# A graph attention layer on one core: low products one step later, last h in other banks, last store by ScalarE

**Profiler page.** How to read it: one execution, slowest core, us unless ns; L and a number is a source line. 1 busy time by engine, 2 the same in 40 slices (tenths; PEclk the granted TensorE clock), 3 DMA queues, 4 the chain that set the end, 5 groups by cost and what they waited for, 6 DMA issues and landing times.

```text
span 1496.0 us, 25761 instructions
## 1 busy us (share of the span) xinstructions
PE 1476.8 (99%) x6603; PEld 1223.5 (82%) x6603; DVE 1414.0 (95%) x1950; ACT 1364.6 (91%) x1899; POOL 1309.0 (88%) x568
## 2 busy tenths in 40 slices
PE   7999999999999999999999999999999999999998
PEld 5878888888888888888888888888888888888887
DVE  7879999999999999999999999999999999999996
ACT  7979989899989998899988998899988999889985
POOL 2569988899988999899998999889998999989995
PEclk9999999999999999999999999999999999999999
DMA  9367666565855577555765558555775557655682
GB/s 322 125 253 257 237 246 249 201 206 198 211 197 196 198 209 211 189 199 207 199 205 203 200 198 214 190 196 198 208 210 195 200 206 198 208 186 198 200 218 88
DMA packets 119581, 307.83 MB, mean 206 GB/s; under 512 B 34144, under 2 KB 52832, under 8 KB 119408
## 3 DMA queue, kind: packets, MB, share of 16 engines
q1 hardware_dynamic: 90384, 299.91, 57.7%
q0 software_dynamic: 29152, 7.37, 5.8%
HBM read 290.46 MB, written 25.20 MB: 211 GB/s over the span
## 4 chain that ended last, share of the span: by engine, by line
PE 97%; DVE 1%; DMA 1%; ACT 0%; POOL 0%; issue 0%; DVEq 0%
PE psum L1107 31%; PE psum L1101 31%; PE psum L1103 31%; PE psum L1035 3%; PE psum L1025 1%; DMA x_sb<-x 1%; DVE stats L652 0%; PE psum L1057 0%; POOL p_lo L418 0%; ACT psum L539 0%; PE psum L1081 0%; PE psum L1165 0%; DVE ring L788 0%; DVE ring L926 0%; DVE ring L707 0%
## 5 line engine op out<-in xcount | busy, mean ns | idle before, releaser
L418 POOL TENSOR_TENSOR p_lo<-ring,p_hi 128x1024 fp32r<-128x1024 f32 x512 | 1246.9, 2489 | 123.9 <-ACT p_hi L561 114.2
L1101 PE MATMUL psum<-p_hi,node_hi 128*128 128x512 f32 x2048 | 797.8, 390 | 2.9 <-DVE ring L747 2.3
L1103 PE MATMUL psum<-p_hi,node_lo 128*128 128x512 f32 x2048 | 796.8, 389 | 0.0
L539 ACT ACTIVATE psum<-r_buf,neg_f,f 128x512 f32<-128x512 f32 x1022 | 757.7, 774 | 38.0 <-DVE ring L802 37.4
L802 DVE SCALAR_TENSOR_TENSOR ring<-psum,f,ring 128x512 f32<-128x512 f32 x1022 | 720.5, 748 | 47.8 <-ACT psum L539 34.6
L819 DVE TENSOR_TENSOR psum<-psum,ring 128x1024 f32<-128x1024 f32 x504 | 617.7, 1226 | 0.1
L561 ACT ACTIVATE p_hi<-ring 128x1024 fp32r<-128x1024 f32 x511 | 542.3, 1061 | 62.0 <-PE psum L1107 60.3
L1107 PE MATMUL psum<-p_lo,node_hi 128*128 128x512 f32 x2048 | 552.1, 389 | 0.3 <-POOL p_lo L418 0.3
L1101 PEld LDWEIGHTS psum<-p_hi,node_hi 128*128 128x128 f32 x2048 | 384.5, 188 | 83.8 <-DVE ring L747 2.7
L1107 PEld LDWEIGHTS psum<-p_lo,node_hi 128*128 128x128 f32 x2048 | 384.3, 188 | 80.9 <-POOL p_lo L418 1.1
L1103 PEld LDWEIGHTS psum<-p_hi,node_lo 128*128 128x128 f32 x2048 | 384.5, 188 | 79.2
(11 more groups left out here) (93 smaller groups left out, 209.9 us busy)
## 6 DMA issues: line engine op xcount, KB each, us to landing
ring<-adj_t SPq DMA_DIRECT2D x256, 1024.0 KB, 4.7
x_sb<-x SPq DMA_DIRECT2D x16, 512.0 KB, 5.7
out<-ring SPq DMA_DIRECT2D x16, 512.0 KB, 3.0
out<-acc POOLq DMA_DIRECT2D x28, 256.0 KB, 4.5
r_buf<-r_rows SPq DMA_DIRECT2D x7, 512.0 KB, 5.4
ring<-x_plus_hw SPq DMA_DIRECT2D x1, 1024.0 KB, 5.2
out<-ring SPq DMA_DIRECT2D x4, 256.0 KB, 2.3
r_buf<-a SPq DMA_DIRECT2D x1, 256.0 KB, 4.0
```

The lines of the kernel that those rows point to most:

```text
L418: nc.gpsimd.tensor_tensor(p_lo[:, k % LS, :], ring_f[:, k, :], p_hi[:, k % HS, :].bitcast(F32), ALU.subtract).then_inc(p_lo_ready, 1)
L539: nc.scalar.activation(psum[:, W0 + half, :], r_buf[:, row, half * 512:(half + 1) * 512], ACT.Relu, bias=neg_f1[:, bass.ts(jt, 1)], scale= ...
L1101: nc.tensor.matmul(psum[:, bank, :], node_hi[:, jt, features(bank)], p_hi[:, jt % HS, columns(bank)], start=(jt == 0), stop=False)
L1103: nc.tensor.matmul(psum[:, bank, :], node_lo[:, jt, features(bank)], p_hi[:, jt % HS, columns(bank)], start=False, stop=False)
```

**Starting point.**

- time, median of 3 runs: 1499.2 us (1498.51 to 1499.31)
- profiled execution: 1497.74 us
- its span: 1496.0 us
- granted TensorE clock: 1.00 of full speed
- TensorE matmuls busy: 1476.8 us, 99%
- VectorE busy: 1414.0 us, 95%
- ScalarE busy: 1364.6 us, 91%
- GpSimd busy: 1309.0 us, 88%
- chain that ended last: TensorE 97% of the span
- TensorE's waits in all: 9.0 us for L485, 2.3 us for L747, 1.5 us for L496, 0.7 us for L707, 0.7 us for L554, 0.3 us for L418

**Computes.**

```python
h = jnp.maximum(_layernorm(x, axis=-1), 0.0)
# _L0_gnn_ref(node=h, adj, W, a):
h = node @ W
s1 = h @ a[:Fdim, 0]
s2 = h @ a[Fdim:, 0]
e = jax.nn.leaky_relu(s1[:, None] + s2[None, :], negative_slope=0.01)
e = jnp.where(adj > 0, e, jnp.float32(NEG_INF))
att = jax.nn.softmax(e, axis=1)
return h + att @ node
# and then
x = x + _L0_gnn_ref(h, adj, L0_gnn_W, L0_gnn_a)
```

**Change tried.** The low products of step n are issued behind the high products of step n + 1, within a block; so `step_done` of step n is counted there. At the end of a block the last low products come at once, and the last step keeps its order. The very first step keeps its low products to itself, in an order of its own. The last group's h goes to banks 1 and 3 instead of 2 and 3, and both halves are taken by VectorE after the masking of step 1. One of the last stores is issued by ScalarE.

```diff
@@ SyncE, the last stores
-                sp.wait_ge(scaled_too, part * 3 + 3)
-                sp.wait_ge(tail_added, part + 1)
-                store_tail(part * TB // 2)
+                if part == 0:
+                    sp.wait_ge(scaled_too, 3)
+                    sp.wait_ge(tail_added, 1)
+                    store_tail(0)
@@ ScalarE, the end
+            act.wait_ge(scaled_too, 6)
+            act.wait_ge(tail_added, 2)
+            act.dma_start(out_t[:, NB * TB - 4:NB * TB - 2, :], out_tail[:, TB // 2:TB // 2 + 2, :])\
+                .then_inc(tail_stored, 16)
@@ VectorE, take_last_h
-                                        psum[:, 2 + pair, :].rearrange("p (k f) -> p k f", f=F),
+                                        psum[:, 1 + 2 * pair, :].rearrange("p (k f) -> p k f", f=F),
@@ VectorE, ahead of the first masking
-            take_last_h(0)
             dve.wait_ge(factors_ready, 3)
@@ VectorE, block_of_rows
                     if first and k == 1:
+                        take_last_h(0)
                         take_last_h(1)
@@ TensorE, step
                 if first:
 
                     pe.wait_ge(half_hi_ready, 1)
-                    pe.wait_ge(h_used, 2 + (NG - 1) * PG + 1)
                     for bank in (0, 2):
                         high_products(bank, jt)
+                    pe.wait_ge(p_lo_ready, 1)
+                    for bank in (0, 2):
+                        low_product(bank, jt)
                     pe.wait_ge(p_hi_ready, 1)
-                    high_products(1, jt)
-                    pe.wait_ge(h_used, 2 + NG * PG)
-                    high_products(3, jt)
-                else:
-                    pe.wait_ge(p_hi_ready, b * T + jt + 1)
-                    for bank in range(NACC):
-                        if isinstance(jt, int) and jt == 0:
-                            if bank == 0:
-                                pe.wait_ge(sums_taken, b)
-                            pe.wait_ge(acc_free, (b - 1) * NACC + bank + 1)
+                    for pair, bank in enumerate((1, 3)):
+                        pe.wait_ge(h_used, 2 + (NG - 1) * PG + pair + 1)
                         high_products(bank, jt)
+                        mm = low_product(bank, jt)
+                    return mm
+                pe.wait_ge(p_hi_ready, b * T + jt + 1)
+                for bank in range(NACC):
+                    if jt == 0:
+                        if bank == 0:
+                            pe.wait_ge(sums_taken, b)
+                        pe.wait_ge(acc_free, (b - 1) * NACC + bank + 1)
+                    high_products(bank, jt)
+
+            def low_products(b, jt):
                 pe.wait_ge(p_lo_ready, b * T + jt + 1)
                 for bank in range(NACC):
                     mm = low_product(bank, jt)
-                return mm
+                mm.then_inc(step_done, 1)
@@ TensorE, rest_of_block
-                    step(b, jt).then_inc(step_done, 1)
+                    step(b, jt)
+                    if jt > jts[0]:
+
+                        low_products(b, jt - 1)
+                low_products(b, jts[-1])
```

More of the change, by code:

```diff
@@ L763, in _ @@
             dve.wait_ge(s2_max_turned, 1)
-            nc.vector.tensor_reduce(s2_max[:, 1:2], psum[:, 1, 0:P], AX_X, ALU.max).then_inc(c_ready, 1)
+            nc.vector.tensor_reduce(s2_max[:, 1:2], psum[:, 2, 0:P], AX_X, ALU.max).then_inc(c_ready, 1)
             dve.wait_ge(c_ready, 1)
@@ L1060, in last_h @@
             def last_h(k, kf):
-                mm = last_part(k, slice(0, F), psum[:, 2 + k // PG, k % PG * F:(k % PG + 1) * F], kf)
+                mm = last_part(k, slice(0, F), psum[:, 1 + 2 * (k // PG), k % PG * F:(k % PG + 1) * F], kf)
                 if k % PG == PG - 1 and kf == KF - 1:
@@ L1072, in _ @@
             pe.wait_ge(s2_max_ready, 1)
-            nc.tensor.matmul(psum[:, 1, 0:P], s2_max[:, 0:1].to_broadcast([P, P]), ident[:, :], start=True, stop=True)\
+            nc.tensor.matmul(psum[:, 2, 0:P], s2_max[:, 0:1].to_broadcast([P, P]), ident[:, :], start=True, stop=True)\
                 .then_inc(s2_max_turned, 1)
```

**Predicted.** TensorE was taken to bound the kernel. From 1499.2 us, block-end stalls add 10.5, the start adds 0.4 and the store takes off 0.1, which gives 1510.0 us, range 1502.5 to 1513.0.

**Outcome.** The edit cost 0.7% of the run time.

The changed kernel took 1509.43 us (median of 6 runs, 1508.75 to 1510.09), the kernel before 1498.86 us in the same comparison (6 runs, 1498.02 to 1499.47). The ratio is 1.007, with a 95% interval of 1.006 to 1.008: 10.6 us slower. The profiled execution's span grew from 1496.0 to 1507.0 us, at a granted TensorE clock of 1.00 in both.

A forecast was written before the change was run, and what follows sets the result against it.

The forecast's parts named there:

- TensorE sets the time, and the change moves matmuls only: Whole kernel: TensorE works without a gap, 2.72 us a step; moving matmuls can gain only at the start and tail.
- A later low product frees a slot of p_hi later, and ScalarE and VectorE fall 1.81 us back: Steady steps: rounding waits for low products, VectorE is locked through the weights; both run 1.81 us later, free inside a block.
- The main cause: Block ends: bank 0 turned out too late for the partial sums, stalls of 1.4 to 1.6 us at 7 ends, 10 to 11 us.
- the way to the other side: Block ends: VectorE has enough slack, nothing stalls, 1.5 us of the start's wait saved, 1497.7 us; no chance of its own.
- The start, a loss of 0.4 us: Kernel start: the 2.26 us wait for the last h shrinks, but step 2's rounding starts 0.3 us later; 0.4 us lost.
- The store by ScalarE, 0.1 us: Kernel tail: issuing a store from ScalarE gives perhaps 0.1 us.

**Why the prediction was right.**

The prediction was 1510.0 us (1502.5 to 1513.0), slower with a chance of 0.81. The measured time was 1509.43 us against 1498.86, 10.6 us more.

**TensorE sets the time, and the change moves matmuls only: right.** TensorE's busy time went from 1476.8 to 1478.0 us in a span that grew by 11.0 us. With the new order kept in the first 40 of 63 steps of a block and the old one behind it the kernel took 1498.42 us against 1498.51 of the kernel before: the order itself costs nothing that can be measured.

**A later low product frees a slot of p_hi later, and ScalarE and VectorE fall 1.81 us back: right.** Against the first matmul of a block's last step ScalarE's rounding moved by 1.82 us and VectorE's turning of bank 0 by 1.81. The path between them was read loosely, though. The prediction took the rounding at 436.36 as the last that ties VectorE to TensorE. The tie ends earlier: VectorE's last wait for weights is ahead of the masking of step 63, at 427.36, and from there it works back to back for 12.40 us until it turns bank 0. With the old order of matmuls brought back from step 58 of each block on, the roundings of steps 62 and 63 no longer waited for TensorE, and the kernel still took 1507.83 us. Nor does the tie hold in all steps: before the change 207 of 511 roundings wait for TensorE. In block 1 none of those in its first 70 us does: there VectorE's maskings come every 2.60 us (299.48, 302.08), faster than TensorE's 2.72, until they have made up for the previous block's end. The forecast needed the tie only at the block's end, where it holds.

**The main cause: VectorE turns bank 0 out too late at each of 7 block ends, and TensorE's small product of the partial sums waits for it: right, and shown.** TensorE waits there 9.2 us in 7 waits, none of which the kernel before has. With every matmul in its old place and only the counting of a finished step moved back by eight matmuls, the kernel took 1510.26 us against 1498.51, with the same 7 waits and 9.2 us. With the low products put back behind their own high products, and all the rest of the change left in, it took 1498.0 us. The forecast was stalls of 1.4 to 1.6 us; the waits read 1.30 us (the first 1.40), and each block end moves TensorE by 1.54 us. Seven times that is 10.8 of the 11.0 us by which the span grew.

The profile of before held this in one subtraction: bank 0 was free at 440.43 and the product began at 440.87, so at most 0.44 us of slack stood against a shift of 1.81. Counted from the matmul ahead of it, the product came 1.46 us later than before, so slack took up 0.35 us of the shift. That answers the way to the other side, in which VectorE had enough slack and nothing stalled. VectorE's busy share of 95% is an average and did not show that it works back to back at the block's end. The Trainium skill, Perfetto Trace Analysis, section Optimization Strategy, says to find the gaps on the saturated engine and then the semaphore behind them, and that gaps which repeat can mean too little SBUF or PSUM for the next tile. The trace agrees with the first: the seven gaps, six of them 1.30 us long, led to VectorE's turning of bank 0. As to the second, here no buffer was taken away, but a slot was given back later, and VectorE's turning of one bank came late with it. Whether a fifth slot of `p_hi` would take up the lag was not tried.

**The start, a loss of 0.4 us: wrong in its reason and not borne out in size.** The reason given was that VectorE, taking both halves of the last h behind masking 1, would let the rounding of step 2 start 0.3 us later. It came earlier: from TensorE's turning of r (84.63 us before, 84.91 after) to that rounding (96.63 and 96.52) it took 12.00 us before and 11.61 after, 0.39 us less. What the prediction left out is that the first half of h no longer stands ahead of masking 0, which with VectorE's wait for that half had taken 1.08 us (masking 0 starts 3.23 us behind the turning of r before, 2.15 after). TensorE did come to wait for that rounding, as forecast, by 1.36 us, and the wait for the last h shrank from 2.26 to 0.34 us. But a wait that the prediction did not have came up, 1.65 us for the low part of step 0, two of whose low products now come ahead of the high products of banks 1 and 3. In all TensorE waited 3.35 us there, against 3.18 before (2.26, 0.65 and 0.27). With the low products put back behind their own high products, the three other parts of the change measured 1498.0 us against 1498.51, a ratio of 0.9997 (0.9987 to 1.0006), which tells neither a loss nor a gain of 0.4 us from nothing. That the sum came out so near to the measured time is luck in part: the block ends cost 10.8 us against the 10.5 of the forecast, and the 0.4 us for the start, which did not show, made up for it.

**The store by ScalarE, 0.1 us: nothing that the traces show.** From the start of VectorE's last instruction to the end of the span there are 3.12 us in both (1492.88 to 1496.0, and 1503.88 to 1507.0). The last store was issued 0.36 us ahead of that instruction instead of 0.29, took 0.44 us to issue instead of 0.42, and landed 2.5 us after its issue instead of 2.4. The Trainium skill, Trainium Kernel Development and Optimization, section Key Constraints, says that issuing transfers from several engines concurrently "only saves the sequencer's issue time". The trace agrees: the issue began 0.07 us earlier, and neither the landing nor the end of the span came sooner.

**What to carry to other kernels.**

Moving work on the saturated engine also moves the signals that hang on it. Before delaying a signal that frees a buffer, follow it to every engine that is locked to it, and subtract: the shift, less the slack at the tightest place where the saturated engine waits for one of them; here 1.81 us against 0.35, seven times. Where the lag is of use elsewhere, end it early enough that the followers can win it back before their busiest stretch. Here the old order from step 40 on was enough: ScalarE needed five steps to lose the lag and VectorE seven. From step 58 on was too late, since VectorE's last tie to TensorE, the masking of step 63, hangs on the count of step 57.

**What the runs showed of the hardware that was not expected.**

A stall can cost more than the idle time that the profile reads. The gap ahead of the small product reads 1.30 us, but TensorE fell back by 1.54 us a block. From the start of the matmul ahead to that of the small product it took 1.46 us more than before (1.69 against 0.23), and from there to the next matmul 0.11 us more (0.24 against 0.13). Matmuls that wait for nothing start 0.23 us apart and are shown as lasting 0.39, so they overlap by 0.16 us. At the stall this overlap is lost, and 1.30 + 0.16 gives the 1.46. The ends of matmuls are modelled in the profile, so the starts are the surer measure; no run tried this by itself.

VectorE shows the same. When it is not held it does a step in 2.46 us, against 2.72 us of TensorE (ScalarE's roundings come every 2.36 us), although its wait in a held step reads only 0.17 us. A held step in the kernel before:

```profile
424.64 1.41 DVE L802 SCALAR_TENSOR_TENSOR ring<-psum,f,ring 128x512 f32<-128x512 f32 x2 [0.17 <-ACT psum L539]
...
425.96 1.22 DVE L819 TENSOR_TENSOR psum<-psum,ring 128x1024 f32<-128x1024 f32 x1
...
427.36 1.41 DVE L802 SCALAR_TENSOR_TENSOR ring<-psum,f,ring 128x512 f32<-128x512 f32 x2 [0.17 <-ACT psum L539]
```

The addition ends at 427.18, and the next masking starts 0.18 us later. With the new order in the first 40 steps only, the addition of a step that is not held ends at 383.73 (382.51 + 1.22), and the next masking starts at 383.64, 0.09 us before that end. So a held step loses the idle 0.17 us and an overlap of 0.09 us, together the 0.26 us between 2.72 and 2.46. In a held step VectorE is busy for 2.55 of 2.72 us, 94%, while 2.46 us, 90%, is what the step needs: its busy share made its room look smaller than it was.
